# Half of the FFN weight pieces rounded beside the projections; int8 quotients; V rounded by ScalarE

## The chip, the core and the metric

The kernel runs on one core of a Trainium2 chip. The metric is the device time of one execution in microseconds. Before the change it is 1144.55 us, the median of 3 runs (1144.43 to 1144.84). The core has TensorE (PE in the profile, its weight loads PEld), VectorE (DVE), ScalarE (ACT), GpSimd (POOL) and SyncE (SP). SP, ScalarE and GpSimd each issue DMAs; the rows call their sequencers SPq, ACTq and POOLq.

## The reference, cut to what matters

Tokens are 8 x 256 = 2048 rows of 512 numbers, for x and for the context.

```
q = layernorm(x) @ Wq + bq            k, v = ctx @ Wkv + bkv         # 16 heads of 32
q, k: scaled by their largest magnitude per row and head to -127..127, rounded, scaled back
v:    the same per channel, over all 2048 keys
attn = softmax(q k^T / sqrt(32));     attn rounded to 0..255 of its row's maximum
x = x + (attn @ v) @ Wp + bp
x = x + ffn(layernorm(x)):  y, w_gating, w_linear rounded to fp8 (e4m3), products in bf16
        gelu(y @ w_gating[0]) * (y @ w_gating[1]), rounded, @ w_linear
```

The FFN's weights (two matrices 512 x 2048 and one 2048 x 512, float32) have to be rounded to e4m3 once. The kernel does this in pieces: it takes |w| x 2^20 (the "magnitude"), the maximum of that and a least value, adds it to w and subtracts it again, which leaves w rounded; the result is written as bf16 to a scratch tensor in HBM, from which the FFN loads it.

## The kernel before, in words

The program is a row of three blocks, and every engine ends one before any begins the next: projections, attention, FFN. The order of work in each engine is written out by hand, with semaphores between the engines.

**Projections** (lines 77 to 468). First the key phase: for each of 16 token tiles n (128 tokens) TensorE multiplies the context columns with Wk (into ps_k) and Wv (into ps_v), 4 float32 matmuls each; after tile 2 it also sums Wq for its mean. VectorE (keys, L341) adds the bias (kf, L349; Vf, L324), takes the largest magnitude per head (L353), the statistics of x (L356, L360), the scale (L358), its reciprocal (L362), divides (L366), rounds by adding and subtracting a large number (L370) and multiplies by the scale again (L372). The exact value of k is then split into three bf16 parts, which are kept side by side: ScalarE casts the high part (L249), GpSimd subtracts it (L220), ScalarE casts the middle (L251), VectorE subtracts again and writes the low part (k_low, L339). SP then transposes the three parts by DMA into k3T. kf and krep have two buffers. After each fourth tile VectorE takes V's largest magnitude (v_largest, L330, L333). Four times, beside tiles 4 to 7, GpSimd also centres Wq (L224). Then the query phase: TensorE multiplies x's columns with Wq; VectorE scales and adds the bias (L381), takes maxima (L384), the scale (L397), its reciprocal (L403), divides (L391) and rounds to int8 (L408). V's reciprocal scale is spread over the partitions by TensorE (L307) and copied by ScalarE (L259); GpSimd multiplies 16 tiles of V by it (L231) and VectorE rounds them four at a time (L429).

**Attention** (lines 471 to 924). For each of 16 query tiles t and 16 heads h: scores from TensorE (L718), their maximum and a copy to SBUF by VectorE (L811), exponentials by ScalarE (L895), transposes by DMA from SP, for half of the heads a split of byte pairs by GpSimd (split, L634), and the product with V (pv, L673). Between these, GpSimd rounds one weight piece (128 x 768 numbers) at a time in three instructions (L615, L617, L620), after ScalarE's magnitudes (L866); it also issues their loads and stores. There are 32 pieces, two in each query tile. The last query tile has its second piece ahead of the last split. At the block's start TensorE transposes the first q (L704) and ScalarE copies it (L860) before any score.

**FFN** (lines 927 to 1174). SP loads the rounded weights and the four chunks of x; TensorE, ScalarE and VectorE work through 4 chunks of 512 tokens.

## Time and profile before

| | |
|---|---|
| median of 3 runs | 1144.55 us |
| profiled execution, its own time | 1143.73 us |
| its span, first to last instruction | 1141.9 us |
| busy PE, DVE, ACT, POOL | 914.2, 978.8, 845.0, 593.8 us |
| mean granted TensorE clock | 0.821 |
| projections | 0 to 190 us |
| attention | 190 to 944 us |
| FFN | 944 to 1142 us |

The stage bounds are those at which the first instructions of the next block begin. A busy time is the sum over an engine's instructions; a timeline row gives start, length and, in brackets, how long the engine stood idle before it and which instruction ended that. A row "x2" merges two instructions that stand behind each other.

### The profile page before, as it was taken

The numbers are of one execution on the slowest core, as the hardware profiler recorded it, in microseconds if no ns is written. First come the engines' busy times: TensorE is split into PE (matmuls) and PEld (weight loads), VectorE is DVE, ScalarE is ACT, GpSimd is POOL, SyncE is SP. The second block draws the span as 40 slices with busy tenths as digits, with TensorE's granted clock in tenths as the row PEclk, the third lists the DMA queues.
The fourth block names the chain that finished last, engine by engine and source line by source line (L and its number), as shares of the span: only waits on it lengthen the run. The fifth ranks groups of instructions, "written<-read, shape, count | busy, mean of one in ns | idle before, by whom it ended". The sixth has DMA issues, their size and how long they took to land. (4 is left out here: it accounts for less than half of the span.)

```text
span 1141.9 us, 20428 instructions
## 1 busy us (share of the span) xinstructions
PE 914.2 (80%) x7235; PEld 406.5 (36%) x7252; DVE 978.8 (86%) x1644; ACT 845.0 (74%) x1225; POOL 593.8 (52%) x447
## 2 busy tenths in 40 slices
PE   8999896787777776878877777877777735999996
PEld 3444342233333333333333333333333322444442
DVE  4798898999999999999999999999999915676775
ACT  1111101999899999999999998998999815888886
POOL 1131170567777778678777777776777740000000
PEclk9999997657777788776787877767867866999998
DMA  8566512699999999999899899999998949001101
GB/s 266 130 158 155 129 56 86 135 168 184 172 177 193 169 189 183 180 174 186 165 196 182 172 190 178 178 181 153 203 170 170 191 90 341 28 1 37 38 30 45
DMA packets 469461, 172.00 MB, mean 151 GB/s; under 512 B 438640, under 2 KB 449392, under 8 KB 469360
## 3 DMA queue, kind: packets, MB, share of 16 engines
q1 hardware_dynamic: 460416, 145.79, 67.0%
q0 software_dynamic: 7936, 23.08, 6.4%
q10 hardware_dynamic: 1008, 1.84, 0.5%
q8 instruction: 57, 0.93, 0.3%
q14 instruction: 44, 0.36, 0.1%
HBM read 46.01 MB, written 15.60 MB: 54 GB/s over the span
## 5 line engine op out<-in xcount | busy, mean ns | idle before, releaser
L895 ACT ACTIVATE prob<-staged_scores,bias 128x2048 uint8<-128x2048 f32 (+1 forms) x256 | 513.0, 2004 | 24.4 <-DMA probT<-prob 12.0
L811 DVE CUSTOM_DVE_ANT_0 staged_scores<-scores_most,zero,stats 128x1536 f32<-128x1536 f32 x256 | 461.9, 1804 | 5.3 <-PE scores_most L718 5.2
L718 PE MATMUL scores_most<-k3T,q3T 96*128 96x512 bf16 x768 | 287.1, 496 | 1.2 <-ACT q3T L860 1.2
L634 POOL CAST probT<-wordsT 128x2048 uint16<-128x2048 uint8 x128 | 240.5, 1896 | 54.0 <-DMA wordsT<-prob 51.2
L718 PE MATMUL scores_last<-k3T,q3T 96*128 96x512 bf16 x256 | 126.9, 496 | 145.4 <-DVE floor L811 144.7
L811 DVE CUSTOM_DVE_ANT_0 staged_scores<-scores_last,zero,least 128x512 f32<-128x512 f32 x256 | 207.2, 809 | 36.8 <-PE scores_last L718 3.1
L673 PE MATMUL misc<-probT,vint 128*32 128x128 f16 x4096 | 109.9, 271 | 33.6 <-POOL probT L634 26.7
L718 PEld LDWEIGHTS scores_most<-k3T,q3T 96*128 96x128 bf16 x768 | 90.5, 118 | 106.9 <-issue 76.0
L615 POOL TENSOR_SCALAR w_sig<-w_sig 128x768 f32<-128x768 f32 x32 | 67.9, 2123 | 115.8 <-ACT w_sig L866 115.8
L673 PEld LDWEIGHTS misc<-probT,vint 128*32 128x32 f16 x4096 | 82.0, 120 | 112.6 <-issue 90.0
L718 PEld LDWEIGHTS scores_last<-k3T,q3T 96*128 96x128 bf16 x256 | 25.6, 100 | 225.3 <-DVE floor L811 216.8
L879 ACT ACTIVATE bias<-floor,log 128x1 f32<-128x1 f32 x256 | 73.0, 285 | 18.8 <-DVE floor L811 16.7
L1090 DVE SCALAR_TENSOR_TENSOR summed<-shifted,act_b 128x512 f32<-128x512 bf16 x64 | 44.2, 691 | 46.4 <-ACT shifted L1030 46.4
L220 POOL TENSOR_TENSOR kf<-kf,krep 128x512 f32<-128x512 f32 x16 | 18.5, 1157 | 99.0 <-ACT krep L249 99.0
L860 ACT COPY q3T<-misc 96x1024 bf16<-96x1024 bf16 x32 | 31.9, 998 | 50.8 <-PE misc L704 50.8
L249 ACT CAST krep<-kf 128x512 bf16<-128x512 f32 x16 | 9.9, 618 | 79.7 <-DVE kf L372 79.7
L1155 PE MATMUL ps_gate<-yT,wg 128*128 128x512 bf16 x250 | 66.2, 385 | 2.0 <-ACT yT L1015 1.1
L1160 PE MATMUL ps_up<-yT,wg 128*128 128x512 bf16 x252 | 66.9, 387 | 0.2
L695 PE MATMUL misc<-Wp,attnT 128*128 128x512 f32 x128 | 66.2, 644 | 0.8 <-DVE attnT L790 0.8
L1134 PE MATMUL ps_out<-wl,hid 128*128 128x512 bf16 x249 | 64.1, 379 | 2.2 <-DVE hid L1094 1.8
L278 PE MATMUL ps_k<-Wkv,cols 128*128 128x512 f32 x128 | 60.2, 614 | 5.1 <-DMA cols<-in_ctx_columns_dram 5.1
L278 PE MATMUL ps_q<-Wq,cols 128*128 128x512 f32 x128 | 56.5, 595 | 4.1 <-DVE qf L381 4.1
(109 smaller groups left out, 1260.6 us busy)
## 6 DMA issues: line engine op xcount, KB each, us to landing
w_in<-in_L_ffn_w_gating_dram POOLq DMA_DIRECT2D x32, 256.0 KB, 3.0
x_in<-in_x_dram SPq DMA_DIRECT2D x16, 256.0 KB, 2.7
cols<-in_x_columns_dram SPq DMA_DIRECT2D x4, 1024.0 KB, 5.8
xres<-in_x_dram SPq DMA_DIRECT2D x16, 256.0 KB, 3.3
w_in<-in_L_ffn_w_linear_dram POOLq DMA_DIRECT2D x32, 128.0 KB, 2.9
wg_scratch<-w_out POOLq DMA_DIRECT2D x32, 128.0 KB, 2.3
x_scratch<-x POOLq DMA_DIRECT2D x16, 256.0 KB, 3.2
x1c<-x_scratch SPq DMA_DIRECT2D x4, 1024.0 KB, 10.7
```

Source lines behind the costliest of these rows:

```text
L278: last = nc.tensor.matmul(out[:, :], cols[:, G % 2, c, (n % QUAD) * P:(n % QUAD + 1) * P], weights[:, c, start:start + D], start=(c == 0), ...
L615: nc.gpsimd.tensor_scalar(w_sig[:, :], w_sig[:, :], E4M3_LEAST, None, ALU.max).then_inc(s_wsig, 1)
L634: nc.gpsimd.tensor_copy(halves_out[:, G % GROUPS_KEPT, j, :, :, :], word_bytes[:, i % 2, :, :, :]).then_inc(s_split, 1)
L673: last = nc.tensor.matmul(pm[j * HD:(j + 1) * HD, 0:P], vint[:, kb, g * P + j * HD:g * P + (j + 1) * HD], probT[:, G % GROUPS_KEPT, j, kb, ...
L695: last = nc.tensor.matmul(pm[:, :], attnT[:, c, :], Wp[:, c, :], start=(c == 0), stop=(c == DC - 1), skip_group_check=True)
L718: nc.tensor.matmul(out, q3T[0:PARTS * HD, h, :], k3T[0:PARTS * HD, h, u * BANK:(u + 1) * BANK], start=True, stop=True).then_inc(s_scores, 1)
L811: return nc.vector.tensor_tensor_reduce(staged[:, T % STAGES, u * BANK:(u + n) * BANK], scores, zero[:, :].broadcast_to([P, n * BANK]), st ...
L879: nc.scalar.activation(bias[:, T % 2:T % 2 + 1], floor[:, T % 2:T % 2 + 1], ACT.Identity, bias=log255[:, :]).then_inc(s_bias, 1)
L895: nc.scalar.activation(out, src, ACT.Exp, bias=bias[:, T % 2:T % 2 + 1], scale=-1.0, accum_out=sums[:, t % 2, h:h + 1]).then_inc(s_exp, 1)
L1134: last = nc.tensor.matmul(ps_o[a][:, :], hid[:, (c * HT + h) % HID_BUFFERS, a * P:(a + 1) * P], wl[:, h, :], start=(h == 0), stop=(h == HT ...
L1155: last = nc.tensor.matmul(ps_g[b][:, :], wg[:, 0, k, h * P:(h + 1) * P], yT[:, k, c * TC:(c + 1) * TC], start=(k == 0), stop=(k == DC - 1))
L1160: last = nc.tensor.matmul(ps_u[b][:, :], wg[:, 1, k, h * P:(h + 1) * P], yT[:, k, c * TC:(c + 1) * TC], start=(k == 0), stop=(k == DC - 1))
```

## The change

The 32 weight pieces are shared out anew: 16 are rounded in the projections, one after each of the key tiles 0, 1, 2, 4, 5, 6, 8, ... 14 (twelve, in space lent by qint), and four behind the key phase (in the space of Wkv). Their magnitudes, and now also their loads and stores, are in ScalarE's program; the three rounding instructions in GpSimd's. The other 16 stay in attention, one in each query tile. The quotients of k and q are written by the division itself as int8, so that VectorE's rounding instructions go; k_low moves behind the product with the scale. V is rounded by ScalarE, by a cast to int8 and one to fp16 for each of 16 tiles, instead of by VectorE. The first q is transposed and copied in the projections, into q3T, which is now kept for attention.

```
@@ gpsimd, projections
+                def round_weights(m):
+                    pool.wait_ge(s_wabs, m + 1)
+                    nc.gpsimd.tensor_scalar(w_sig[:, :], w_sig[:, :], E4M3_LEAST, None, ALU.max).then_inc(s_wsig, 1)
+                    pool.wait_ge(s_wsig, m + 1)
+                    nc.gpsimd.tensor_tensor(w_in(m), w_in(m), w_sig[:, :], ALU.add).then_inc(s_wsum, 1)
+                    pool.wait_ge(s_wsum, m + 1)
+                    wait(pool, s_wout, m * 32)
+                    nc.gpsimd.tensor_tensor(w_out[:, :], w_in(m), w_sig[:, :], ALU.subtract).then_inc(s_wr, 1)
                 for n in range(NT):
                     pool.wait_ge(s_khi, n + 1)
                     nc.gpsimd.tensor_tensor(kf[:, p, :, :], kf[:, p, :, :], krep[:, p, :, 0, :], ALU.subtract).then_inc(s_krest, 1)
...
+                    if piece_at(n) is not None:
+                        round_weights(piece_at(n))
+                round_weights(W_EARLY)
                 pool.wait_ge(s_qint, 1)
...
+                for m in range(W_EARLY + 1, W_PIECES_FIRST):
+                    round_weights(m)
@@ scalar, projections
+                def load_piece(m):
+                    act.dma_start(w_in(m)[:, 0:WG_COLS], wg_from[m, :, :]).then_inc(s_win[m % 2], 16)
+                    act.dma_start(w_in(m)[:, WG_COLS:W_COLS], wl_from[m, :, :]).then_inc(s_win[m % 2], 16)
+                def store_piece(m):
+                    act.wait_ge(s_wr, m + 1)
+                    act.dma_start(wg_to[m, :, :], w_out[:, 0:WG_COLS]).then_inc(s_wout, 16)
+                    act.dma_start(wl_to[m, :, :], w_out[:, WG_COLS:W_COLS]).then_inc(s_wout, 16)
+                def magnitudes(m):
+                    if m > 0:
+                        store_piece(m - 1)
+                    if m == W_EARLY:
+                        act.wait_ge(s_v_ps, NT)
+                        load_piece(m)
+                    if m + 1 < W_PIECES_FIRST and m + 1 != W_EARLY:
+                        load_piece(m + 1)
+                    act.wait_ge(s_win[m % 2], 32 * (m // 2 + 1))
+                    nc.scalar.activation(w_sig[:, :], w_in(m), ACT.Abs, scale=E4M3_SHIFT).then_inc(s_wabs, 1)
...
                     nc.scalar.copy(krep[:, p, :, 0, :], kf[:, p, :, :]).then_inc(s_khi, 1)
+                    if piece_at(n) is not None and n > 0:
+                        magnitudes(piece_at(n))
                     act.wait_ge(s_krest, n + 1)
                     nc.scalar.copy(krep[:, p, :, 1, :], kf[:, p, :, :]).then_inc(s_kmid, 1)
...
+                for m in range(W_EARLY, W_PIECES_FIRST):
+                    magnitudes(m)
+                store_piece(W_PIECES_FIRST - 1)
                 act.wait_ge(s_vrow, 1)
...
+                    nc.scalar.copy(v8[:, n % 2, :], Vf[:, n, :]).then_inc(s_v8, 1)
+                    nc.scalar.copy(vint[:, n, :], v8[:, n % 2, :]).then_inc(s_vint, 1)
@@ vector, keys(n)
-                    if n > 0:
-                        k_low(n - 1)
-                    nc.vector.tensor_tensor(k, k, krecip..., ALU.mult).then_inc(s_kdiv, 1)
+                    nc.vector.tensor_tensor(k8..., k, krecip..., ALU.mult).then_inc(s_kdiv, 1)
...
-                    nc.vector.tensor_scalar(flat(kf, p), flat(kf, p), ROUND, -ROUND, ALU.add, ALU.add).then_inc(s_kround, 1)
-                    nc.vector.tensor_tensor(k, k, kscale..., ALU.mult).then_inc(s_kval, 1)
+                    nc.vector.tensor_tensor(k, k8..., kscale..., ALU.mult).then_inc(s_kval, 1)
+                    if n > 0:
+                        k_low(n - 1)
@@ gpsimd, attention
-                    round_weights(2 * t)
+                    round_weights(t)
                     split(NG * t + 1)
...
                     split(NG * t + 2)
-                    round_weights(2 * t + 1)
                     split(NG * t + 3)
```

ScalarE's program in the key phase before, from the first key tile's casts; L249 casts the high part of K, L251 the middle:

```order
L249 CAST krep<-kf 128x16x32
L251 CAST krep<-kf 128x16x32
L249 CAST krep<-kf 128x16x32
L251 CAST krep<-kf 128x16x32
L249 CAST krep<-kf 128x16x32
L251 CAST krep<-kf 128x16x32
```

And now, one key tile with a piece and its neighbours; L327 and L331 are the casts, w_out_first holds the piece before, qint the piece that is being loaded:

```order
L327 CAST krep<-kf 128x16x32
L307 DMA wg_scratch<-w_out_first 128x512
L308 DMA wl_scratch<-w_out_first 128x256
L301 DMA qint<-in_L_ffn_w_gating_dram 128x512
L302 DMA qint<-in_L_ffn_w_linear_dram 128x256
L320 ACTIVATE w_sig_first<-qint 128x768
L331 CAST krep<-kf 128x16x32
L327 CAST krep<-kf 128x16x32
```

Two stores, two loads and the magnitudes now stand between the two casts of one tile.

GpSimd's program of the key phase before, after the last set-up instruction:

```order
L220 TENSOR_TENSOR kf<-kf,krep 128x512 x5
L224 TENSOR_TENSOR Wq<-Wq,qf 128x512
L220 TENSOR_TENSOR kf<-kf,krep 128x512
L224 TENSOR_TENSOR Wq<-Wq,qf 128x512
L220 TENSOR_TENSOR kf<-kf,krep 128x512
```

And now, from key tile 1 on:

```order
L271 TENSOR_TENSOR kf<-kf,krep 128x512
L261 TENSOR_SCALAR w_sig_first<-w_sig_first 128x768
L263 TENSOR_TENSOR qint<-qint,w_sig_first 128x768
L266 TENSOR_TENSOR w_out_first<-qint,w_sig_first 128x768
L271 TENSOR_TENSOR kf<-kf,krep 128x512
L261 TENSOR_SCALAR w_sig_first<-w_sig_first 128x768
L263 TENSOR_TENSOR qint<-qint,w_sig_first 128x768
L266 TENSOR_TENSOR w_out_first<-qint,w_sig_first 128x768
L271 TENSOR_TENSOR kf<-kf,krep 128x512 x2
L275 TENSOR_TENSOR Wq<-Wq,qf 128x512
```

Each of the subtractions of a key tile has the three instructions of a piece behind it, but for the fourth tile of each four.

GpSimd's last rows in attention before:

```order
L600 TENSOR_TENSOR xres<-xres,bp 128x512
L634 CAST probT<-wordsT 128x2048 x2
L615 TENSOR_SCALAR w_sig<-w_sig 128x768
L617 TENSOR_TENSOR w_in<-w_in,w_sig 128x768
L620 TENSOR_TENSOR w_out<-w_in,w_sig 128x768
L622 DMA wg_scratch<-w_out 128x512
L623 DMA wl_scratch<-w_out 128x256
L634 CAST probT<-wordsT 128x2048 x2
L604 DMA x_scratch<-x 128x512
```

And now:

```order
L682 TENSOR_TENSOR xres<-xres,bp 128x512
L716 CAST probT<-wordsT 128x2048 x4
L686 DMA x_scratch<-x 128x512
L682 TENSOR_TENSOR xres<-xres,bp 128x512
L686 DMA x_scratch<-x 128x512
```

The last split no longer has a piece ahead of it.

## Rows read from the trace of the kernel before

**Rows 1.** Busy time (count) of each engine by stretch, granted clock, DMA share, GB/s

```profile
0.00:130.00 130.00, 123.14 (x280) 53.93 (x280) 101.89 (x190) 23.05 (x36) 25.42 (x29) 1.00 0.67 172
...
190.00:916.00 726.00, 555.72 (x5912) 245.59 (x5912) 683.08 (x1097) 663.48 (x894) 532.32 (x392) 0.75 0.96 178
916.00:944.00 28.00, 9.23 (x111) 5.13 (x104) 3.42 (x8) 2.10 (x5) 11.89 (x10) 0.65 0.33 78
```

**Rows 2.** Groups of instructions, 0 to 190 us: busy us, mean ns, idle before

```profile
L278 PE MATMUL ps_k<-Wkv,cols 128*128 128x512 f32 x128 | 60.2, 614 | 5.1 <-DMA cols<-in_ctx_columns_dram 5.1
...
L231 POOL TENSOR_TENSOR Vf<-Vf,bk 128x512 f32<-128x512 f32 x16 | 22.7, 1450 | 9.0 <-ACT bk L259 9.0
L220 POOL TENSOR_TENSOR kf<-kf,krep 128x512 f32<-128x512 f32 x16 | 18.5, 1157 | 99.0 <-ACT krep L249 99.0
...
L251 ACT CAST krep<-kf 128x512 bf16<-128x512 f32 x16 | 9.9, 618 | 20.3 <-POOL kf L220 20.3
```

**Rows 3.** Timeline of VectorE, the last key tile: start us, length us

```profile
117.99 0.69 DVE L349 TENSOR_TENSOR kf<-ps_k,bk 128x512 f32<-128x512 f32 x1 [1.07 <-PE ps_k L278]
...
120.39 0.16 DVE L358 TENSOR_SCALAR kscale<-kmax 128x16 f32<-128x16 f32 x1
...
121.30 0.68 DVE L366 TENSOR_TENSOR kf<-kf,krecip 128x512 f32<-128x512 f32 x1
122.01 0.43 DVE L370 TENSOR_SCALAR kf<-kf 128x512 f32<-128x512 f32 x1
122.47 0.69 DVE L372 TENSOR_TENSOR kf<-kf,kscale 128x512 f32<-128x512 f32 x1
...
123.80 3.71 DVE L330 TENSOR_REDUCE vquad<-Vf 128x512 f32<-128x2048 f32 x1
...
129.72 0.75 DVE L381 SCALAR_TENSOR_TENSOR qf<-ps_q,rstd,bq 128x512 f32<-128x512 f32 x1
```

**Rows 4.** Timeline of VectorE in the query phase, while GpSimd runs L231

```profile
148.78 1.52 DVE L391 TENSOR_TENSOR qf<-qf,stats 128x512 f32<-128x512 f32 x1
150.22 1.23 DVE L397 TENSOR_SCALAR stats<-qmax 128x16 f32<-128x16 f32 x1
```

**Rows 5.** Timeline of all engines, 59 to 61 us

```profile
59.43 1.27 POOL L224 TENSOR_TENSOR Wq<-Wq,qf 128x512 f32<-128x512 f32 x1
...
59.90 0.84 DVE L358 TENSOR_SCALAR kscale<-kmax 128x16 f32<-128x16 f32 x1
```

**Rows 6.** Timeline of all engines in attention, 484 to 489 us: one piece

```profile
484.71 0.83 ACT L866 ACTIVATE w_sig<-w_in 128x768 f32<-128x768 f32 x1
...
485.63 2.12 POOL L615 TENSOR_SCALAR w_sig<-w_sig 128x768 f32<-128x768 f32 x1 [2.75 <-ACT w_sig L866]
...
487.83 1.81 POOL L617 TENSOR_TENSOR w_in<-w_in,w_sig 128x768 f32<-128x768 f32 x1
```

**Rows 7.** Timeline of ScalarE's DMA issues at the start

```profile
2.16 0.98 ACTq L150 DMA_DIRECT2D Wkv<-in_L_xattn_Wkv_dram  x2
```

**Rows 8.** Timeline of TensorE, 4 to 20 us

```profile
4.74 6.14 PE L278 MATMUL ps_k<-Wkv,cols 128*128 128x512 f32 x8 [4.74 <-DMA cols<-in_ctx_columns_dram]
...
14.69 3.70 PE L278 MATMUL ps_k<-Wkv,cols 128*128 128x512 f32 x8 [0.37 <-DMA cols<-in_ctx_columns_dram]
```

**Rows 9.** Timeline of all engines where attention begins, 187 to 196 us

```profile
190.31 0.10 POOL L636 MEMSET zero<- 128x1 f32 x1 [23.02 <-POOLq L152]
...
192.56 1.46 PE L718 MATMUL scores_most<-k3T,q3T 96*128 96x512 bf16 x3 [1.16 <-ACT q3T L860]
```

**Rows 10.** Timelines of SP, GpSimd and TensorE at the end of attention

```profile
914.86 5.94 SPq L581 DMA_TRANSPOSE probT<-prob  x2
...
922.32 3.73 POOL L634 CAST probT<-wordsT 128x2048 uint16<-128x2048 uint8 x2
...
926.26 1.90 PE L673 MATMUL misc<-probT,vint 128*32 128x128 f16 x64 [10.20 <-POOL probT L634]
```

**Rows 11.** DMA issues, 905 to 935 us: count, median us from issue to landing

```profile
probT<-prob SPq DMA_TRANSPOSE x4, 5.4
```

More of the change, by code:

```diff
@@ L74, in carry, with gating_pieces, linear_pieces, projections @@
     eng.sem_inc(passed, 1)
-def projections(nc, x2, xT_d, cT_d, A_Wq, A_bq, A_Wkv, A_bkv, keep):
-    k3T, vint, vscale, vout, q_d, qlast, stats, ident, identb, qrep = keep
+W_PIECES = 2 * NT
+W_PIECES_FIRST = NT
+WG_COLS = 2 * D * F // P // W_PIECES
+WL_COLS = F * D // P // W_PIECES
+W_COLS = WG_COLS + WL_COLS
+def gating_pieces(a):
+    return a.rearrange("a (b r) f -> (a b) (r f)", b=P // 2).rearrange("p (n c) -> n p c", c=WG_COLS)
+def linear_pieces(a):
+    return a.rearrange("(p r) f -> p (r f)", p=P).rearrange("p (n c) -> n p c", c=WL_COLS)
+def projections(nc, x2, xT_d, cT_d, A_Wq, A_bq, A_Wkv, A_bkv, A_wg, A_wl, wg_d, wl_d, keep):
+    k3T, vint, vscale, vout, q_d, qlast, stats, ident, identb, qrep, q3T = keep
     QUAD = 4
     NQ = NT // QUAD
+    W_EARLY = NT - NQ
+    def piece_at(n):
+        return n - n // QUAD if n % QUAD != QUAD - 1 else None
     ctx = ExitStack()
@@ L118, in projections @@
         ps_m, ps_r = pb("ps_m"), pb("ps_r")
+        q0_ps = [ps_k[b][:, :].bitcast(BF16).rearrange("p (h t) -> p h t", h=HB) for b in range(2)]
         s_wk = [sem(f"wk_in{c}") for c in range(DC)]
@@ L143, in projections @@
         s_vdiv, s_vint, s_vsum = sem("v_divided"), sem("v_rounded"), sem("v_out_scale")
+        s_v8, s_q0T, s_q03T = sem("v_as_int8"), sem("first_q_transposed_in_psum"), sem("first_q_transposed")
+        s_win = [sem(f"w_first_loaded{i}") for i in range(2)]
+        s_wabs, s_wsig, s_wsum, s_wr, s_wout = (sem("w_first_abs"), sem("w_first_sigma"), sem("w_first_summed"),
+                                                sem("w_first_rounded"), sem("w_first_stored"))
         s_stat, s_qrep0 = sem("q_stats"), sem("first_q_repeated")
@@ L259, in _ @@
                 nc.scalar.copy(row[:, :], ps_r[:, :]).then_inc(s_row, 1)
+                act.wait_ge(s_klo, NT)
+                for b in range(2):
+                    act.wait_ge(s_q0T, b + 1)
+                    nc.scalar.copy(q3T[0:PARTS * HD, b * HB:(b + 1) * HB, :], q0_ps[b][0:PARTS * HD, :, :]).then_inc(s_q03T, 1)
+                for n in range(NT):
+                    act.wait_ge(s_vdiv, n + 1)
+                    nc.scalar.copy(v8[:, n % 2, :], Vf[:, n, :]).then_inc(s_v8, 1)
+                    act.wait_ge(s_v8, n + 1)
+                    nc.scalar.copy(vint[:, n, :], v8[:, n % 2, :]).then_inc(s_vint, 1)
+                act.wait_ge(s_q03T, 2)
+                act.wait_ge(s_vint, NT)
+                act.wait_ge(s_wout, 32 * W_PIECES_FIRST)
             @block.tensor
@@ L308, in _ @@
                         last.then_inc(s_vrow, 1)
+                    if n == 8:
+                        pe.wait_ge(s_qrep0, 1)
+                        pe.wait_ge(s_kf, NT)
+                        pe.wait_ge(s_identb, 1)
+                        for b in range(2):
+                            for h in range(HB):
+                                last = nc.tensor.transpose(q0_ps[b][0:PARTS * HD, h, :],
+                                                           qrep[:, b * HB + h, :, :].rearrange("t a d -> t (a d)"), identb[:, :])
+                            last.then_inc(s_q0T, 1)
                     G = NQ + n // QUAD
@@ L764, in jobs @@
                         project(t - 1, 2 * h - 27)
[L766 removed]
+                pe.sem_inc(s_qT, 2)
                 for u in range(3):
@@ L901, in jobs @@
                         scaled(t - 1, 2)
-                    if t < NT and h == 3:
+                    if 0 < t < NT and h == 3:
                         q_columns(t, 1)
@@ L1197, in build @@
             sb("qrep", [P, H, PARTS, HD], BF16),
+            sb("q3T", [P, H, P], BF16),
         )
-        projections(nc, x2, A_xT, A_cT, A_Wq, A_bq, A_Wkv, A_bkv, keep)
+        projections(nc, x2, A_xT, A_cT, A_Wq, A_bq, A_Wkv, A_bkv, A_wg, A_wl, wg_d, wl_d, keep)
         attention(nc, x2, A_Wp, A_bp, A_wg, A_wl, x1_d, wg_d, wl_d, keep, x1_mv)
```

83 lines of the change are left out of this document (35 added, 48 removed).

## The prediction

> **What bounds the kernel now.** I read the busy time by stage first. It shows three programs in a row: projections to 190 us, attention to 944, FFN to the end [rows 1]. In attention VectorE is busy 683 of 726 us (the rest are short gaps between its own instructions), so neither ScalarE's 0.83 us for a piece's magnitudes nor GpSimd's rounding is on the path there; the exception is its last 28 us, where VectorE does 3.4 us of work. Then the groups of the projection stage [rows 2]: TensorE has 128 instructions for K, as many for V, 0.43 us start to start, so a token tile n needs 16 x 0.43 = 6.86 us; it is busy 123 of 130 us and sets the pace. GpSimd's key line (L220, called krest below) works 18.5 us and waits 99. That idle time is what the change fills. Last, VectorE's timeline of one key tile [rows 3]: from one kf to kscale 2.40 us, to kdiv 0.91 (k_low included), then 0.71, 0.46, 0.61: 5.1 us, and 3.71 + 0.6 = 4.3 more in each fourth tile (v_largest). Mean 6.2 against TensorE's 6.86: slack of 0.7 us a tile.
>
> **What GpSimd's work does to VectorE.** The rows of the query phase matter most. While GpSimd multiplies V (L231), L391, a product of two SBUF tensors, takes 1.52 us, and L397, 16 numbers per partition, takes 1.23 [rows 4]. Alone such instructions take 0.68 and 0.16: L366 in rows 3 is L391's twin, L358 is L397's. In the key phase L358 took 0.84 us at 59.90 and ended at 60.74, when L224 on GpSimd (59.43 + 1.27) had ended at 60.70 [rows 5]. GpSimd pays too: L231 takes 1.45 us on average [rows 2] against 1.27 for the same shape in L224 [rows 5]. So a VectorE instruction of these kinds and a GpSimd instruction run one after the other, and the later one waits the whole rest of the earlier. Instructions that read PSUM or one tensor without such a rate (L349, L353, L381, L384) keep their times.
> The Trainium skill says the same of the pair of ports (SBUF — State Buffer, section SBUF: two separate sides): an exclusive lock held for a whole instruction, against VectorE instructions with two SBUF inputs as well. No row shows k_low (L339) meeting a GpSimd instruction; by that rule it waits like L391, and were it free, a group of four tiles below would be about 1 us shorter.
>
> **The change part by part.**
> I call the casts of ScalarE khi (L249) and kmid (L251), the divisions and products of VectorE kdiv (L366) and kval (L372). A piece costs GpSimd 2.12 and twice 1.81 us [rows 6] plus 0.16 of gaps: 5.9 us. ScalarE issues four DMAs for it at 0.49 us each (0.98 for two, [rows 7]) and takes the magnitudes in 0.83. Its order is: wait for the rounding of piece m-1, store it (2 DMAs), load m+1 (2 DMAs), magnitudes of m. So between two pieces GpSimd gets nothing for 2.0 + 0.83 + 0.1 = 2.9 us, in which only krest (L220, 1.16) runs: a piece takes 8.8 us at least. The cast kmid (0.62, [rows 2]) stands behind the magnitudes and k_low waits for kmid; kf(n+2) and the transpose of K wait for k_low.
> VectorE loses L370 (0.46 a tile); the int8 forms of kdiv and kval are taken at 0.68 as now (both ends: 0.43, which L370 takes, and 0.8). A tile is then 2.40 to kscale, 0.5 to kdiv, 0.71 to kval, 0.60 and 0.55 for it and k_low: 4.8 us. Four instructions of it (kscale, kdiv, kval, k_low: 1.9 us) exclude GpSimd's.
> I follow four tiles, kf(5) at 0, by these lengths alone. kdiv 3.0 to 3.6; GpSimd's first op of the piece of tile 4 then runs to 5.7; kval waits for it, k_low behind it, kf(6) at 6.9. The second and third op end at 8.7 and 10.6. kscale(6) is ready at 9.3, waits to 10.6; kdiv waits for krest(5), 11.9 to 12.5; kval to 13.2. ScalarE comes with the next magnitudes at 13.4 and kmid(5) at 14.1, when the next piece's first op holds GpSimd to 15.7: k_low(5) ends and kf(7) starts at 16.3. The same once more: 9.4 us, kf(8) at 25.7. In tile 8 kdiv ends at 31.3, v_largest takes 4.3, kval(8) and k_low(7) end at 36.8, and only after kval(8) does ScalarE start on the next piece (no piece belongs to tile 7). So four tiles take 36.8 us instead of 4 x 6.86 = 27.45: VectorE, GpSimd and ScalarE in a ring, TensorE waiting about 2 us a tile.
> Key phase: TensorE can deliver K(4) at 4.74 + 6.14 [rows 8], four tiles of 6.86 and 3.4 for Wq's mean, 41.7; the ring walked from tile 0 is hardly later, 43.3, and tile 4 takes as long as tile 8 above, 11.2: kf(5) at 54.5. Two groups to kf(13): 128.1; three tiles 25.7: 153.8. Then the last piece on GpSimd (3.7), krest, kmid, table and root, rstd: q(0) at 161.8 instead of 129.72 [rows 3]: +32.
> Loads and stores: a load has a whole turn of the ring, 9 us, to land; 12 pieces bring 7 MB to the 22 that go through in these 130 us at a DMA share of 0.67 [rows 1]: hidden, and up to 1 us a piece if a landing takes over 9. The new wait of kdiv's twin for q(3) on piece 11 (rounded at 157.5) and that of TensorE before q(8) on the repeated q(0) (behind piece 12, about 174) come long before they are due: 0.
> Without any waiting for each other the same ring gives 30.8 a group (three pieces of 8.8, and v_largest before the fourth), the phase +13.
> Query phase: piece 12 is loaded only now (issue 2 us, landing 3); its rounding starts at 166; pieces 12 to 15 at 9.5 us each (8.8 and a part of VectorE's holds) end at 201. Only then ScalarE stores and copies the row, 203, and the 16 products L231 take what they took, 22.7 [rows 2]: 225.7, with the last two casts to int8 and fp16 227. Before, GpSimd stood idle for the last 23.02 us [rows 9]. VectorE needs 2.3 us of its own a query tile and the two waits of rows 4, 0.84 and 1.07: 16 x 4.2 = 67, to 229. I take 228.5 for the start of attention, against 190.3 [rows 9]: +38.
> Start of attention: first transposes and copy of q go, the scores began at 192.56 behind them [rows 9]: -2.2 (ends: -1, if the first score matmuls meet a colder clock, and -2.5).
> End of attention: the last P.V product starts at 926.26, after two casts which began at 922.32, and in GpSimd's order stand right behind the rounding of the last piece [rows 10]. That piece goes from the slot. What is late next is the last transpose of P; the issues of the last two end at 920.8 [rows 10], and with the median of 5.4 us from the start of an issue to landing [rows 11], the second one started halfway, it is there about 923. Saves 3.4 (ends: 2 and 4.5).
> Rest of attention: 0, under VectorE's 683 us; FFN: 0, its weights are stored long before (ends -1 and +1).
> Sum against the profiled 1143.73 us (1141.9 of span and 1.8 around it): +38 - 2.2 - 3.4 = +32.4, 1176.1. The median shown is 0.8 above that execution: 1177.
>
> **The rivals.**
> The ring without the waits for each other. For: no row shows int8 operands or k_low under GpSimd. Against: L391, L397 and L358 [rows 4, 5]. Price: q(0) at 143, pieces end at 180, row 182, L231 at 1.27 each 20.3, casts 1.3: 204, +14; -5.6: 1153. Cases between it and mine share its chance.
> TensorE slows down. In rows 1 its clock is 1.00 in a stretch with hardly a wait and 0.75 in attention, with 556 of 726 us busy; the first 8 instructions of the program took 6.14 us and later 8 took 3.70 [rows 8]. With 2 us idle a tile the engine may spend part of the key phase at 1.2 GHz. One tile would need up to 13.7 us there; were it half the time, 10.3 instead of 9.2 on average, +1.1 x 13 = 14: 1191. Against: it catches up once it is busy throughout.
> Faster: the pieces are hidden whole. It needs GpSimd and VectorE side by side and DMA issues a third cheaper than 0.49 us, so that a group fits in 28 us and L231 starts before 167. Then the end of the projections stays or comes 2 earlier (four L429 of 1.16 are gone), and with -5.6 it is 1138. It decides below +5.6 us at the end of the projections. For: GpSimd's idle 99 us are more than 12 x 5.9 = 71. Against: the chain through ScalarE, and rows 4.
> The change does nothing: not likely, as the rows of program order show it in every engine; an even sum of +5.6 and -5.6 would look so.
>
> **How the numbers follow.** My case 0.66, 1165 to 1188. Without or with few mutual waits 0.15, 1148 to 1165. Slower clock 0.09, 1185 to 1200. Hidden 0.07. Even 0.03. A measurement of this kernel can tell about 0.2% from no change. So faster 0.07, same 0.03, slower 0.90; range 1149 to 1191, my case alone 1165 to 1188.
>
> **What would show it.** Right: kval, kdiv, kscale and k_low of about 1.5 to 2.5 us in many tiles; kf 36 to 37 us apart over four tiles; TensorE waiting for kf; four ACT-queue DMAs and magnitudes between the subtraction of one piece and the maximum of the next; L231's successor starting after 195; q(0) near 162; the last P.V product no longer behind a rounding. Wrong: kf at 27.5 us a group, or VectorE's instructions at their old durations beside GpSimd; then the ring or the mutual waiting is wrong. If the end of the projections is right and the total not, attention was not VectorE's alone.

## The result and the profile after

The changed kernel takes 1165.09 us (median of four runs, 1164.39 to 1165.71). The kernel before, run on the same chip, took 1144.69 (four runs, 1144.43 to 1145.41). The ratio is 1.0174, with a 95% interval from 1.0161 to 1.0187: slower, by 20.4 us. The forecast was 1177.0 with a range of 1149 to 1191. It is just inside the likeliest case (1165 to 1188), by 0.1 us. The direction was right; the size was 12 us too large. One term of the sum, the key phase, is off by as much; the other misses (-2.5, -1.0, +3.8, -0.4) cancel each other, which is luck.

The two profiled spans are 1141.9 and 1163.3 us. Where the 21.3 us between them lie, read from the timelines (q(0) is the first instruction of the query phase, L486; the FFN block starts with SyncE's first load in it; `lower` is VectorE's custom instruction that reduces a tile of scores, L889; the expectations below also call its first and last one the lower matmul):

| stretch | forecast | measured |
|---|---|---|
| start to q(0) | +32 | +20.4 (from 129.72 to 150.17) |
| q(0) to the start of attention | +6 | +6.4 (attention starts at 217.13 instead of 190.31) |
| start of attention to the first `lower` | -2.2 | -2.0 |
| first to last `lower` | 0 | -2.5 (717.6 instead of 720.1) |
| from there to the last P.V product | -3.4 | -4.4 (7.58 instead of 11.94) |
| last P.V to the FFN block | 0 | +3.8 |
| FFN block | 0 | -0.4 |

The busy time by stretch of the kernel after, in the columns of [rows 1]:

```profile
0.00:130.00 130.00, 115.33 (x258) 49.42 (x259) 102.55 (x152) 25.52 (x39) 84.92 (x57) 0.99 0.75 201
...
150.00:217.00 67.00, 55.28 (x140) 24.41 (x140) 59.99 (x90) 25.17 (x39) 48.70 (x29) 0.93 0.33 88
217.00:938.00 721.00, 550.58 (x5888) 241.21 (x5892) 682.75 (x1097) 654.24 (x876) 412.88 (x285) 0.76 0.90 166
```

In the first 130 us GpSimd (fifth pair) went from 25 to 85 us, and TensorE from 123 to 115: it lost its place as the engine that is always busy. VectorE's 102.55 hides two opposite changes: it ran fewer instructions in that time (152 against 190), and they took longer. TensorE's granted clock was 0.99 on average, so it was hardly slow, it waited. In attention VectorE has 683 us of work, before and after.

The groups of instructions of the projections (busy us, mean ns, idle before) say which ones grew. First the kernel before (0 to 190 us), then the changed one (0 to 217 us):

```profile
L372 DVE TENSOR_TENSOR kf<-kf,kscale 128x512 f32<-128x512 f32 x16 | 11.1, 693 | 0.6
...
L366 DVE TENSOR_TENSOR kf<-kf,krecip 128x512 f32<-128x512 f32 x16 | 10.9, 679 | 0.0
...
L339 DVE TENSOR_TENSOR krep<-kf,krep 128x512 bf16<-128x512 f32 x16 | 10.1, 631 | 0.0
```

```profile
L261 POOL TENSOR_SCALAR w_sig_first<-w_sig_first 128x768 f32<-128x768 f32 x16 | 35.5, 2221 | 26.2 <-ACT w_sig_first L320 26.1
...
L271 POOL TENSOR_TENSOR kf<-kf,krep 128x512 f32<-128x512 f32 x16 | 21.2, 1324 | 31.3 <-ACT krep L327 31.3
...
L470 DVE TENSOR_TENSOR v<-kf,krecip 128x512 int8<-128x512 f32 x16 | 20.0, 1251 | 0.6
L445 DVE TENSOR_TENSOR krep<-kf,krep 128x512 bf16<-128x512 f32 x16 | 17.2, 1073 | 5.8 <-ACT krep L331 5.8
...
L504 DVE TENSOR_SCALAR stats<-qmax 128x16 f32<-128x16 f32 x16 | 15.2, 948 | 0.0
L474 DVE TENSOR_TENSOR kf<-v,kscale 128x512 f32<-128x512 int8 x16 | 15.0, 938 | 0.4
```

kdiv (L366, now L470), k_low (L339, now L445) and kval (L372, now L474) take 0.68 us each where nothing is beside them; 16 of each would be 33 us and are 52. GpSimd's subtraction of the keys (krest, now L271) had 99 us of idle time ahead of it [rows 2] and now has 31. TensorE's waits for DMA stayed (5.1 us before, 6.3 now); those for VectorE grew from 4.1 us, all ahead of q's products, to 20.3: 8.1 ahead of V's products for Vf, 12.2 ahead of q's for qf.

### The profile page after: what moved, and what is told of

It is laid out like the page before. It is cut to its first block and busy times, and to the rows that moved or that the text cites. A ratio compares the mean times of both kernels' runs of the same rounds, so it can differ in the third digit from the quotient of the medians.

```text
span 1163.3 us, 20411 instructions
## 1 busy us (share of the span) xinstructions
PE 915.6 (79%) x7235; PEld 404.0 (35%) x7252; DVE 999.7 (86%) x1608; ACT 868.9 (75%) x1257; POOL 565.5 (49%) x383
## 5 line engine op out<-in xcount | busy, mean ns | idle before, releaser
L889 DVE CUSTOM_DVE_ANT_0 staged_scores<-scores_most,zero,stats 128x1536 f32<-128x1536 f32 x256 | 461.9, 1804 | 2.4 <-PE scores_most L799 2.4
L889 DVE CUSTOM_DVE_ANT_0 staged_scores<-scores_last,zero,least 128x512 f32<-128x512 f32 x256 | 207.2, 810 | 35.5 <-PE scores_last L799 1.9
L754 PE MATMUL misc<-probT,vint 128*32 128x128 f16 x4096 | 106.9, 266 | 11.9 <-DMA probT<-prob 5.8
L754 PEld LDWEIGHTS misc<-probT,vint 128*32 128x32 f16 x4096 | 79.2, 118 | 90.0 <-issue 66.8
L697 POOL TENSOR_SCALAR w_sig<-w_sig 128x768 f32<-128x768 f32 x16 | 33.9, 2119 | 127.9 <-ACT w_sig L944 127.9
L375 PE MATMUL ps_q<-Wq,cols 128*128 128x512 f32 x128 | 60.2, 626 | 12.2 <-DVE qf L486 12.2
L375 PE MATMUL ps_v<-Wkv,cols 128*128 128x512 f32 x128 | 59.6, 609 | 8.4 <-DVE Vf L430 8.1
L1106 ACT ACTIVATE shifted<-act_b 128x512 bf16<-128x512 bf16 x64 | 40.6, 634 | 16.3 <-DVE act_b L1181 16.2
L261 POOL TENSOR_SCALAR w_sig_first<-w_sig_first 128x768 f32<-128x768 f32 x16 | 35.5, 2221 | 26.2 <-ACT w_sig_first L320 26.1
```

The source lines that it names most:

```text
L375: last = nc.tensor.matmul(out[:, :], cols[:, G % 2, c, (n % QUAD) * P:(n % QUAD + 1) * P], weights[:, c, start:start + D], start=(c == 0), ...
L754: last = nc.tensor.matmul(pm[j * HD:(j + 1) * HD, 0:P], vint[:, kb, g * P + j * HD:g * P + (j + 1) * HD], probT[:, G % GROUPS_KEPT, j, kb, ...
L889: return nc.vector.tensor_tensor_reduce(staged[:, T % STAGES, u * BANK:(u + n) * BANK], scores, zero[:, :].broadcast_to([P, n * BANK]), st ...
```

## The experiments

Unless said otherwise, each kernel is the changed one with one edit. The kernel before, timed beside them, spread wider here (1140.6 to 1145.9) than in the first comparison, so ratios are given with their intervals.

**All 32 pieces back in attention**, the other edits kept.

```
-W_PIECES_FIRST = NT
+W_PIECES_FIRST = 0
@@ gpsimd, attention
-                    round_weights(t)
+                    round_weights(2 * t)
...
                     split(NG * t + 2)
+                    round_weights(2 * t + 1)
```

> The changed kernel with all 32 weight pieces back in attention, two per query tile as in the kernel before; the int8 quotients, the rounding of V on ScalarE and the early transposes of the first query tile stay. Theory A (the pieces in the projections cost the time, through GpSimd's instructions beside VectorE's and ScalarE's turn between two pieces): four key tiles take 27.5 us again, q(0) is at 128 to 130, the first lower matmul of attention at 187 to 192, the last P.V product stands behind a rounding as in the kernel before; time 1136 to 1142 us, below the kernel before. Rival B (the int8 quotients or the rounding of V by ScalarE cost it): q(0) stays near 150 and the time at 1160 or more. Rival C (half and half): 1147 to 1158.

Measured: 1139.2 us, ratio to before 0.9954 (0.9937 to 0.9971). Four key tiles take 27.5 us, q(0) is at 130.1, the first `lower` is at 190.4, and the last P.V product starts 12.1 us behind the last one. So the 26 us between this kernel and the changed one are those of the pieces. The int8 quotients, V on ScalarE and the early q are worth about 5 us, and not a loss.

**Only the rounding shortened.** GpSimd's three instructions run on one column in the projections; all of ScalarE's loads, stores and magnitudes stay.

```
-nc.gpsimd.tensor_scalar(w_sig[:, :], w_sig[:, :], E4M3_LEAST, None, ALU.max)
+nc.gpsimd.tensor_scalar(w_sig[:, 0:1], w_sig[:, 0:1], E4M3_LEAST, None, ALU.max)
...the sum and the difference likewise
```

> The changed kernel, but of the 16 pieces rounded in the projections GpSimd computes one column instead of 768 in each of its three instructions (the rest of their rounding is left out); ScalarE still loads, stores and takes the magnitudes of all 16, and every wait stays. Theory A (GpSimd's long instructions holding VectorE's off, and the other way round, are the larger part of the 20 us in the key phase): four key tiles take 27.5 to 29 us, q(0) is at 130 to 135, the projections end at about 190; time 1137 to 1143 us. Rival B (ScalarE's four DMA issues and the magnitudes between khi and kmid delay kmid and k_low by themselves): four key tiles stay above 31 us, time 1155 or more.

Measured: 1136.55 us, ratio 0.9927 (0.9903 to 0.9951); 27.5 us for four key tiles, q(0) at 130.6. This is theory A: ScalarE's part of a piece and the traffic of its loads and stores cost nothing by themselves.

**No DMA between two pieces.**

```
-                    if m > 0:
-                        store_piece(m - 1)
...
-                    if m + 1 < W_PIECES_FIRST and m + 1 != W_EARLY:
-                        load_piece(m + 1)
+                    if m > 0:
+                        act.wait_ge(s_wr, m)
```

> The changed kernel without the loads and stores of pieces in ScalarE's order during the projections: only pieces 0 and 1 are loaded, and are rounded again and again (pieces 2 to 15 of the result are not computed), and stores of the same size are issued by SyncE behind the key phase. GpSimd's 48 rounding instructions keep their full length, and the magnitudes stay. Theory A (both parts of the ring count: the mutual waiting, and 2 us of DMA issues in which GpSimd gets no piece): four key tiles take 29 to 31.5 us instead of 33.1, q(0) is at 138 to 145; time 1152 to 1160 us. Rival B (the mutual waiting alone sets the pace): 33 us for four tiles, 1163 to 1166 us. Rival C (ScalarE's issues are all of it): 27.5 us, q(0) at 130 to 133, 1140 to 1147 us.

Measured: 1165.44 us, ratio 1.0190 (1.0169 to 1.0210), the time of the changed kernel; 33.5 and 33.8 us for four key tiles, q(0) at 153.3, 3 us later than in the changed kernel, and then a query phase 3.7 us shorter. Rival B. My own theory named two parts of the ring, and one of them, the 2 us of DMA issues in which GpSimd gets no piece, is none: with it gone, the waits of VectorE land on other instructions (kval's mean goes from 938 to 1515 ns) and the group is as long as before.

**Which pairs hold each other off**, measured by itself.

```
+                    for i in range(ND):
+                        ops[y](i).then_inc(s_d, 1)
@@ gpsimd, beside it
+                        for i in range(NP):
+                            ops[x](i).then_inc(s_p, 1)
```

> A program of its own that measures which instructions of GpSimd and VectorE exclude each other; it computes no result (its output is zeros). 28 phases: VectorE runs six instructions of one of seven kinds while GpSimd runs nothing, or four of one of three kinds on 128x768 (maximum with a constant, one input; sum of two tensors; difference written as bf16). Theory A (the port is held for the whole instruction by whichever has it): VectorE's products of two SBUF tensors and its fast instructions on one wait for GpSimd's whole rest, behind each of the three kinds alike, so that six of them take 6 to 9 us more than alone; reads of PSUM and the reduction keep their times. Rival B (an instruction of GpSimd with one input gives the port up early, as traces of the changed kernel suggest with about 0.7 of 2.12 us): beside the maximum VectorE's instructions take at most 0.8 us more each, or nothing at all, and beside the two-input kinds the whole 1.8 us.

The timeline shows each phase as one row: first alone, then beside the maximum (L50), then beside the sum (L51). Six products of two SBUF tensors (L38), six of 16 numbers (L41), six fast ones of one tensor (L42), six that read PSUM (L43):

```profile
5.30 3.70 DVE L38 TENSOR_TENSOR o<-a,b 128x512 f32<-128x512 f32 x6
...
16.72 0.56 DVE L41 TENSOR_SCALAR os<-s 128x16 f32<-128x16 f32 x6
17.39 2.10 DVE L42 TENSOR_SCALAR o<-a 128x512 int8<-128x512 f32 x6
19.59 3.68 DVE L43 TENSOR_TENSOR o<-ps,b 128x512 f32<-128x512 f32 x6
...
27.11 9.08 POOL L50 TENSOR_SCALAR g<-pa 128x768 f32<-128x768 f32 x4 [26.69 <-DVE os L44]
27.13 4.99 DVE L38 TENSOR_TENSOR o<-a,b 128x512 f32<-128x512 f32 x6
...
54.87 1.20 DVE L41 TENSOR_SCALAR os<-s 128x16 f32<-128x16 f32 x6 [4.37 <-POOL g L50]
...
63.42 3.98 DVE L42 TENSOR_SCALAR o<-a 128x512 int8<-128x512 f32 x6 [7.35 <-POOL g L50]
...
89.41 10.12 DVE L38 TENSOR_TENSOR o<-a,b 128x512 f32<-128x512 f32 x6 [4.91 <-POOL g L50]
89.53 8.86 POOL L51 TENSOR_TENSOR g<-pa,pb 128x768 f32<-128x768 f32 x4
...
120.14 5.41 DVE L41 TENSOR_SCALAR os<-s 128x16 f32<-128x16 f32 x6
127.25 8.52 DVE L42 TENSOR_SCALAR o<-a 128x512 int8<-128x512 f32 x6 [1.69 <-POOL g L51]
...
135.87 3.68 DVE L43 TENSOR_TENSOR o<-ps,b 128x512 f32<-128x512 f32 x6
```

Beside the sum, four of six products wait for the rest of a GpSimd instruction: 10.12 instead of 3.70, 1.6 us a meeting. Beside the maximum only two of the six wait, 0.65 us each (4.99), though that instruction is the longer one, 2.12 against 1.81 us. Products that read PSUM keep 3.68. Rival B, in one run.

**Only the maximum at full length**, the other two on one column (as in the shortened kernel above):

> The changed kernel, but of the 16 pieces rounded in the projections only GpSimd's maximum with a constant (one input) runs on 768 columns; its sum and its difference run on one column (that part of the rounding is left out). Theory A (a one-input instruction holds VectorE off for its first 0.65 us alone): four key tiles take 27.5 to 29 us, q(0) is at 130 to 135, time 1136 to 1143 us, within 5 us of the kernel with all three on one column. Rival B (it is GpSimd's order, in which the product of the next key tile stands behind the 2.1 us maximum, or a hold for the whole instruction): four key tiles over 29.5 us, time 1145 or more.

Measured: 1140.91 us, ratio 0.9960 (0.9945 to 0.9975); 28.9 and 27.2 us for four tiles, q(0) at 132.2, and 4.4 us above the shortened kernel: theory A.

**Only the sum and the difference at full length**, the maximum on one column:

> The changed kernel, but of the 16 pieces in the projections the maximum runs on one column (the bound of the smallest weights is left out for the others), and the sum and the difference, both with two inputs, on all 768. Theory A (the two-input instructions carry the cost): four key tiles take 31 to 33 us, q(0) is at 142 to 150, time 1155 to 1165 us. Rival B (the cost is that of GpSimd's load as a whole, which is a third lower here): four key tiles below 30.5 us, time 1142 to 1153 us.

Measured: 1162.09 us, ratio 1.0152 (1.0137 to 1.0166); 33.2 and 32.9 us for four tiles, q(0) at 149.0. Theory A, with groups and q(0) at its upper edge. The two two-input instructions carry the whole length of a group, and the longest of the three adds nothing to it; in the total it is worth 3 us.

**A two-input instruction in the maximum's place.**

```
+        w_zero = sb("w_zero", [P, 256], FP32)
...
-nc.gpsimd.tensor_scalar(w_sig[:, :], w_sig[:, :], E4M3_LEAST, None, ALU.max)
+nc.gpsimd.tensor_tensor(w_sig3, w_sig3, w_zero[:, :].unsqueeze(1).broadcast_to([P, 3, 256]), ALU.add)
```

> The changed kernel, but in the 16 pieces of the projections a sum with a tile of zeros (two inputs, about 1.8 us) takes the place of the maximum with a constant (one input, 2.12 us); the lower bound of the smallest weights is left out by it. Theory A (the key phase came out at 33.1 us for four tiles, and not at the 36.8 forecast, because the one-input maximum lets VectorE go after 0.65 us): four key tiles take 35 to 38 us though GpSimd's instruction is 0.3 us shorter, q(0) is at 154 to 163, time 1169 to 1178 us. Rival B (the forecast was off for another reason, ScalarE's cheaper DMA issues or the order): four key tiles stay at 32 to 34 us, time 1162 to 1167 us.

Measured: 1180.43 us, ratio 1.0310 (1.0295 to 1.0325), and 37.8 and 37.6 us for four tiles. q(0) is at 165.7 and the time 2 us above what I expected, both on the far side. An instruction that is 0.3 us shorter made the kernel 15 us slower. kscale shows it directly. In the timeline of the changed kernel it stands beside the maximum:

```profile
89.17 2.12 POOL L261 TENSOR_SCALAR w_sig_first<-w_sig_first 128x768 f32<-128x768 f32 x1 [1.15 <-ACT w_sig_first L320]
89.23 0.78 DVE L464 TENSOR_SCALAR kscale<-kmax 128x16 f32<-128x16 f32 x1
...
90.34 0.69 DVE L470 TENSOR_TENSOR v<-kf,krecip 128x512 int8<-128x512 f32 x1
91.06 0.69 DVE L474 TENSOR_TENSOR kf<-v,kscale 128x512 f32<-128x512 int8 x1
```

It ends 0.84 us after the maximum's start, and kdiv runs at its own 0.69 while the maximum is still at work. Here it stands beside the sum with zeros:

```profile
68.61 1.79 POOL L266 TENSOR_TENSOR w_sig_first<-w_sig_first,w_zero 128x768 f32<-128x768 f32 x1
68.64 1.80 DVE L469 TENSOR_SCALAR kscale<-kmax 128x16 f32<-128x16 f32 x1
...
70.48 1.81 POOL L268 TENSOR_TENSOR qint<-qint,w_sig_first 128x768 f32<-128x768 f32 x1
70.76 2.08 DVE L475 TENSOR_TENSOR v<-kf,krecip 128x512 int8<-128x512 f32 x1
72.37 2.14 POOL L271 TENSOR_TENSOR w_out_first<-qint,w_sig_first 128x768 bf16<-128x768 f32 x1
72.87 2.18 DVE L479 TENSOR_TENSOR kf<-v,kscale 128x512 f32<-128x512 int8 x1
```

Each of VectorE's three waits for one of GpSimd's three: kscale ends with it, kdiv and kval 0.55 us behind it, which is most of their own length. So it is not GpSimd's load as such: a shorter instruction in the same place made the kernel slower.

Is it the number of inputs that decides? In the kernels above that and the kind of instruction change together. A third kind stands in the traces, GpSimd's cast of the first q from int8 to bf16, which has one input. In the shortened kernel:

```profile
141.74 1.46 POOL L283 CAST qrep<-qint 128x1536 bf16<-128x1536 int8 x1
...
141.99 1.23 DVE L521 TENSOR_SCALAR vscale<-vm 128x4 f32<-128x4 f32 x1
```

Alone vscale takes 0.17 us, as in the kernel before at 141.41. Here it ends at 143.22, with the cast (143.20). It does so beside that cast in the kernels with the sum and the difference alone and with the sum of zeros too. So one input is not enough to let VectorE go early: the maximum with a constant does, this cast does not. What sets them apart was not tried.

**The end of attention without the projections.** From the kernel with all pieces in attention, the very last piece is moved to query tile 1:

```
-                    round_weights(2 * t + 1)
+                    if t < NT - 1:
+                        round_weights(piece(t, 1 + (t == 1)))
                     split(NG * t + 3)
```

> As the kernel with all 32 pieces in attention, but the second piece of the last query tile is taken in query tile 1, which rounds three; so nothing is rounded behind the last scores, and the projections carry no piece. Theory A (the end of attention gained by itself, whatever the projections do): the last P.V product starts 7.5 to 8.5 us after the last lower matmul's ending on VectorE instead of 11.9, and the time is 3 to 5 us under that of the kernel with all pieces in attention: 1133 to 1137 us, the lowest of all. Rival B (GpSimd's drain ahead of the FFN block is 6.6 us instead of 3.0 wherever the last slot rounds nothing): P.V starts early all the same, but the FFN block starts no earlier, 1138 to 1141 us. Rival C (three pieces in one query tile hold VectorE up): one query tile of attention is over 2 us longer, 1137 or more.

Measured: 1138.59 us, ratio 0.9951 (0.9938 to 0.9963). The mechanism of A is there: P.V starts 7.6 us behind the last `lower`, and the FFN block 25.4 instead of 28.0. The time is rival C's, but its cause is only part of it: query tile 1, with three pieces, takes 47.2 us instead of 44.6. Another 2.0 us lie behind P.V, where TensorE's last eight matmuls of attention take 5.68 us at a granted clock of 0.71 (924 to 932 us), and 3.70 at 1.00 (928 to 933) in the kernel with all pieces in attention. GpSimd's drain (the instruction with which it ends a block) is 2.9, so B is out.

**The same piece rounded last of all**, behind GpSimd's last two casts:

```
                     split(NG * t + 2)
-                    round_weights(2 * t + 1)
+                    if t + 1 < NT:
+                        round_weights(2 * t + 1)
                     split(NG * t + 3)
+                round_weights(WN - 1)
```

> As the kernel with all 32 pieces in attention, but GpSimd rounds the very last piece behind its last two casts instead of ahead of them; no query tile has three. Theory A (the end of attention is gained without the 2.6 us that query tile 1 lost with three pieces): the last P.V product starts 7.5 to 8.5 us after the last lower matmul's end, query tile 1 takes 44.6 us again, the rounding is over before the residual needs GpSimd; 1132 to 1137 us, 3 to 6 us under the kernel with all pieces in attention and 1 to 3 under the one with three in tile 1. Rival B (the piece's rounding or its stores become what the FFN block waits for): P.V starts early but the FFN block starts no earlier, 1138 to 1141 us.

Measured: 1133.84 us (five runs, 1133.61 to 1134.69), ratio to before 0.9917 (0.9904 to 0.9931). This kernel beats both: 10 us under before, 31 under the changed one. P.V starts 8.4 us behind the last `lower`, 3.7 earlier than with the piece ahead of the casts. The rest of the 5.4 us between the two medians is not the edit's: in the profiled runs attention starts 1.7 us earlier here, behind the same projections. And 1.6 of the 10 us to the kernel before are those last eight matmuls (3.70 us instead of 5.33). GpSimd's timeline and TensorE's last P.V product:

```profile
912.75 1.90 POOL L700 CAST probT<-wordsT 128x2048 uint16<-128x2048 uint8 x1 [1.38 <-DMA wordsT<-prob]
914.62 2.12 POOL L681 TENSOR_SCALAR w_sig<-w_sig 128x768 f32<-128x768 f32 x1
916.83 1.81 POOL L683 TENSOR_TENSOR w_in<-w_in,w_sig 128x768 f32<-128x768 f32 x1
...
917.83 1.90 PE L741 MATMUL misc<-probT,vint 128*32 128x128 f16 x64 [6.33 <-DMA probT<-prob]
...
924.36 1.26 POOL L666 TENSOR_TENSOR xres<-xres,bp 128x512 f32<-128x512 f32 x1 [1.87 <-DMA x_scratch<-x]
```

P.V now waits for a transpose's landing and the rounding lies beside it. The residual's sum, 924.36, is still in time.

**The kernel before with that one edit**:

```
@@ gpsimd, attention, kernel before
-                    round_weights(2 * t + 1)
+                    if t + 1 < NT:
+                        round_weights(2 * t + 1)
                     split(NG * t + 3)
+                round_weights(2 * NT - 1)
```

> The kernel before with one edit: GpSimd rounds the last of the 32 pieces behind its last two casts of attention. Neither the int8 quotients nor V on ScalarE nor the early transposes are in it. Theory A (the gain at the end of attention adds to that of those three edits): the last P.V product starts 7.5 to 8.5 us after the last lower matmul's end, time 1138 to 1141 us, 3 to 6 us under the kernel before; the rest to 1133.8 us is what the three edits bring. Rival B (the end of attention brings nothing here): 1143 us or more.

Measured: 1141.32 us, ratio 0.9973 (0.9959 to 0.9986), between A and B and just outside of A's ranges: P.V is 8.8 us behind the last `lower`, 3.2 us earlier than before, and the time follows by 2.7. From here to 1133.84 are 7.5 us; with the rounding ahead of the casts the int8 quotients, V on ScalarE and the early q brought 5.0. The intervals of the ratios are about 1.5 us wide to each side, so these two are not told apart.

**GpSimd's drain.** The 3.8 us between the last P.V product and the FFN block were in no forecast. The instructions of the block's end in the kernel before and after (ns, then the start in us):

```profile
L553 POOLq DRAIN  x1: 2924/2924/2924, 940.6 to 940.6; - x1
```

```profile
L635 POOLq DRAIN  x1: 6597/6597/6597, 958.6 to 958.6; - x1
```

It is 2.9 to 3.0 us in all five kernels with 32 pieces in attention, and 6.597 in every one of those above that has 16. First, 48 short instructions more, to make GpSimd's program as long as before:

```
                     split(NG * t + 3)
+                    for i in range(3):
+                        nc.gpsimd.memset(pad[:, :], 0.0).then_inc(s_pad, 1)
```

> The changed kernel with 48 short GpSimd instructions more in attention (three memsets of one column behind each query tile's last cast), so that its program there is about as long as with two pieces a tile. It asks about GpSimd's drain at the end of the attention block, which took 2.9 to 3.0 us in the kernels that round all pieces in attention and 6.6 us in those that round 16 of them in the projections. Theory A (the number or place of GpSimd's instructions decides): the drain is not 6.6 us. Rival B (it is something else, the number of GpSimd's DMAs for one): 6.6 us again.

Measured: 6.597 us, 1165.13 us in one run. Rival B. Then the DMAs:

```
-pool.dma_start(w_in[:, 0:WG], wg_flat[W_PIECES_FIRST + n, :, :]).then_inc(s_win, 16)
+for r in (slice(0, 64), slice(64, P)):
+    pool.dma_start(w_in[r, 0:WG], wg_flat[W_PIECES_FIRST + n, r, :]).then_inc(s_win, 16)
...the other load and both stores likewise
```

> The changed kernel with each of GpSimd's loads and stores of a piece in attention issued as two halves of 64 partitions, so that it issues as many DMAs there as the kernel before (144 instead of 80). Theory A (their number decides the length of GpSimd's drain behind attention): the drain is about 3 us instead of 6.6, and the FFN block starts 3 us earlier. Rival B (it does not): 6.6 us.

Measured: one run of 1180.79 us, with a drain of 2.0 us, and the FFN block starts 24.4 us behind the last `lower` instead of 28.9. So GpSimd's DMAs in attention change the drain's length, in one run. By what rule is open: 144 gave 2.0 here and 2.9 to 3.0 in the others. And the split cost 19 us elsewhere: most query tiles take 46.2 instead of 44.95 us. ScalarE's exponentials, from 400 to 600 us, in the changed kernel and in this one:

```profile
L973 ACT ACTIVATE prob<-staged_scores,bias 128x2048 uint8<-128x2048 f32 (+1 forms) x71 | 142.3, 2004 | 4.2 <-DMA probT<-prob 1.9
```

```profile
L975 ACT ACTIVATE prob<-staged_scores,bias 128x2048 uint16<-128x2048 f32 (+1 forms) x70 | 140.3, 2004 | 13.3 <-DMA wordsT<-prob 5.9 <-DMA probT<-prob 5.2 <-ACT bias L959 0.2
```

They now wait for transposes to land, 11.1 us in 200 instead of 1.9, and VectorE waits 5.2 us for scores instead of 0.6, with the DMA engines busy 92% of that stretch in both kernels. How the 64 more transfers come to delay them is not shown.

## Why the prediction was right, and where it was not

**Right: GpSimd and VectorE hold each other off, and so TensorE waits.** kdiv, kval and k_low have means of 1.25, 0.94 and 1.07 us; taking the rounding away alone (1136.55) takes the whole loss away, and the swap of the maximum for a shorter sum shows that it is the waiting and not the load.

**Mis-sized: the key phase, +32 forecast, +20.4 measured.** The step that failed is "the later one waits the whole rest of the earlier", taken for all three of GpSimd's instructions. It is true of the sum and the difference, not of the maximum. In my walk, kval waited for the first op to 5.7, k_low(5) for the next one to 15.7, and both dragged kf behind them. In the trace the maximum lets VectorE go after 0.65 us. Of the 11.6 us too many, 0.8 lie ahead of kf(5), 7.5 in the two groups to kf(13) and 3.4 behind them. The walk as a sum stands: with a two-input instruction there, a group takes 37.7 us on average, where I had 36.8, and q(0) is at 165.7, where I had 161.8; without the maximum a group takes 33.0, and with it 33.1. The rows that I had for the rule were [rows 4] and [rows 5], both beside two-input instructions of GpSimd (L231, L224). No row of the trace before showed a one-input instruction of GpSimd beside a VectorE instruction of these kinds, and of that pair I gave no bounds, though I bounded others.

The Trainium skill (SBUF — State Buffer, section SBUF: two separate sides) says that a GpSimd instruction that starts first holds the shared pair of ports for its whole length. The runs agree for instructions with two inputs (2.28 us for a 0.68 us product behind 1.8) and for the cast above, and differ for the maximum: 0.65 of 2.12 us. The measurement decides.

**Wrong, though it changed nothing: the ring through ScalarE.** The order of its DMAs is as described. Two stores, two loads and the magnitudes take from 104.94 to 107.65 us, 2.7 us, where I had 2.9. But it bounds nothing at 33 us a group: "a piece takes 8.8 us at least" makes 26.4 for three, and without the DMAs the group was 33.5 to 33.8. The rival without mutual waits, 1153, rested on that ring and fell with it. No run keeps GpSimd's full length and takes only the waits away; that they are the cause rests on the five kernels with a part of the rounding or of the ring changed, taken together. The rival that hides the pieces asked for cheaper DMA issues, and they would not have helped.

**Right by its total, with luck: the query phase.** q(0) to the start of attention was forecast at 67 us and is 67.0. VectorE is what ends it, as forecast, its last instruction at 216.29. GpSimd's 16 products of V took 22.4 us instead of 22.7, and V's last cast began at 211.36. But I took both waits of [rows 4] in every query tile, 31 us in all. L504's mean is 0.95 us and L498's 1.12, so the waits are 0.78 and 0.44, 19 us in all. What fills the gap was in no term: 4.6 us of VectorE for V's scales (L515 to L525; 1.9 before), and 5.2 us in which it waits for q from TensorE. The first of these waits goes with the clock. TensorE had stood idle for 10.95 us, at a granted clock of 0.50 in the last of them, and its first eight matmuls took 5.58 us instead of 3.70:

```profile
145.00:150.00 5.00, 0.00 (x0) 0.00 (x0) 3.77 (x7) 2.12 (x3) 2.39 (x2) 0.50 0.94 259
```

```profile
150.97 5.58 PE L375 MATMUL ps_q<-Wq,cols 128*128 128x512 f32 x8 [10.95 <-DVE qf L486]
...
156.59 0.75 DVE L486 SCALAR_TENSOR_TENSOR qf<-ps_q,rstd,bq 128x512 f32<-128x512 f32 x1 [1.56 <-PE ps_q L375]
```

**Right: the start of attention**, -2.2 forecast, -2.0 measured. The clock was no colder than before: 0.50 in both, from 190 to 196 us and from 217 to 222, and the first three score matmuls took 1.46 us in both.

**Right in mechanism, then given back: the end of attention.** P.V starts 7.58 instead of 11.94 us behind the last `lower`, 4.4 earlier (forecast 3.4). It waits, as forecast, for the last transpose:

```profile
944.16 1.90 PE L754 MATMUL misc<-probT,vint 128*32 128x128 f16 x64 [5.84 <-DMA probT<-prob]
```

But I credited it in full, as if nothing stood behind it. The drain of GpSimd, 3.7 us longer, took most of it. I had not looked at what an engine does between its last instruction and the end of its block.

**Missed: attention itself, -2.5.** In the kernel before, one query tile took 47.2 us and all others at most 45.5. Each of the five kernels with 32 pieces in attention has such a tile late on (46.1 to 47.2 us), those with 16, the one with split transfers aside, have none over 45.5. Why only one tile pays for two pieces was not tried.

**The clock** is 0.99 on average in the first 130 us, but it does fall once, to 0.50 from 121 to 124 us, after 3.49 us without work. V's products of that tile take 5.11 us instead of 3.70:

```profile
120.00:130.00 10.00, 8.82 (x18) 3.92 (x19) 9.83 (x17) 1.97 (x3) 8.46 (x5) 0.83 0.72 175
```

```profile
121.18 5.11 PE L375 MATMUL ps_v<-Wkv,cols 128*128 128x512 f32 x8 [3.49 <-DVE Vf L430]
```

The tile is no longer for it: kf(14) comes 7.23 us behind kf(13), and kf(10) came 7.24 behind kf(9) at the full clock. So the rival's mechanism is there, but for 3 us and not for half of the key phase, and its 14 us are not.

## What to carry to other kernels

An engine that is idle is not free capacity. Before moving work to GpSimd, list for each of its instructions which VectorE instructions it will meet, and price each pair: 1.6 us of waiting for one two-input instruction of 768 columns, 0.65 for a maximum with a constant, none for a product that reads PSUM. Here it was the kind of instruction, not its length, that decided. One input alone is no promise: the cast held VectorE to its end. So measure the pair. And when the last item of a loop is all that stands before a dependent chain, move just that item behind the chain: it gave 3.7 us here and 3.2 in the kernel before, where it acts, and cost nothing elsewhere that the traces show.

## What I had not expected of the hardware

- GpSimd's maximum with a constant (128x768, 2.12 us) holds VectorE off for its first 0.65 us only. Both sides pay: of four maxima beside VectorE's products two took 2.46 and 2.47 us.
- GpSimd's cast from int8 to bf16 (128x1536, 1.46 us), with one input as well, holds VectorE to its end: 16 or 4 numbers per partition, 0.17 us alone, took up to 1.43 us and ended with it.
- VectorE's fast instructions on one tensor are held as well: six of 0.42 us took 8.52 us beside the sum instead of 2.10.
- GpSimd's drain at the end of a block took 2.0, 2.9 to 3.0 or 6.6 us with different DMAs issued in it, and it can be on the path.
- At a DMA share of 0.92, splitting 64 small transfers in two made most query tiles 1.25 us longer, in one run.
